# Cross attention in 8-bit steps: from tiles of 128 queries of one head to tiles of 64 queries of both heads of a pair

**Profile.** The page is one execution under the profiler, slowest core; times in us unless marked ns, Lnnn a source line. Parts: engine busy times, 40 slices in busy tenths (PEclk is TensorE's granted clock), DMA queues, the critical chain, the costliest instruction groups (busy, mean ns, idle before and its releaser), DMA issues.

```text
span 7583.4 us, 240693 instructions
## 1 busy us (share of the span) xinstructions
PE 6767.9 (89%) x62198; PEld 3955.8 (52%) x63237; DVE 6634.6 (87%) x12777; ACT 6109.1 (81%) x10587; POOL 5586.4 (74%) x6186
## 2 busy tenths in 40 slices
PE   4897799999998999899989998999899989994999
PEld 2444355555555555555555555555555555552676
DVE  4888899999999999999999999999999999994211
ACT  1443599999999999899999998999899989993222
POOL 0443588988888898889888888888898889881000
PEclk9998899999999999999999999999999999995999
DMA  2555555575557555755575556555655565553000
GB/s 73 166 167 167 114 115 113 114 131 114 113 113 130 113 113 116 126 113 113 116 128 113 114 115 126 113 113 117 126 113 114 115 127 114 116 113 79 3 3 3
DMA packets 2678474, 835.41 MB, mean 110 GB/s; under 512 B 2533398, under 2 KB 2652742, under 8 KB 2678118
## 3 DMA queue, kind: packets, MB, share of 16 engines
q1 hardware_dynamic: 2678246, 832.67, 53.8%
HBM read 125.86 MB, written 79.43 MB: 27 GB/s over the span
## 4 chain that ended last, share of the span: by engine, by line
DVE 34%; issue 29%; PE 16%; ACT 8%; DVEq 2%; ACTq 0%; DMA 0%; POOL 0%; SPq 0%; POOLq 0%
DVE MX L1075 31%; ACT R L889 8%; PE PS L781 4%; PE PS L676 3%; PE PS L666 3%; PE PS L797 3%; PE PS L685 1%; PE PS L789 1%; DVEq L1074 1%; DVE OA L1103 1%; DVE sm L1097 0%; DVEq L1103 0%; DVE BS L1085 0%; DVE BS L1087 0%; PE PS L760 0%
## 5 line engine op out<-in xcount | busy, mean ns | idle before, releaser
L1075 DVE TENSOR_REDUCE MX<-PS 128x1 f32<-128x482 f32 (+1 forms) x10037 | 5781.8, 648 | 155.2 <-PE PS L666 55.6
L889 ACT ACTIVATE R<-PS,BS 128x1024 uint8<-128x1024 f32 (+1 forms) x4784 | 5606.9, 1202 | 376.0 <-PE PS L676 267.2
L513 POOL TENSOR_SCALAR RB<-X 128x1024 bf16<-128x1024 uint8 x4784 | 4929.7, 1047 | 780.8 <-PE PS L685 575.5
L666 PE MATMUL PS<-arena,QP 128*128 (+1 forms) x10037 | 3645.7, 370 | 202.9 <-DVE MX L1075 154.4
L676 PE MATMUL PS<-arena,QP 128*128 x8529 | 2624.1, 379 | 186.0 <-issue 165.2
L685 PEld LDWEIGHTS PS<-VB,RB 128*128 128x128 bf16 x38272 | 1643.3, 96 | 740.8 <-DVEq L1105 173.3
L685 PE MATMUL PS<-VB,RB 128*128 128x16 bf16 x38272 | 1665.9, 170 | 132.8 <-DVEq L1105 101.1
L676 PEld LDWEIGHTS PS<-arena,QP 128*128 (+1 forms) x9568 | 916.9, 96 | 1191.6 <-issue 890.6
L666 PEld LDWEIGHTS PS<-arena,QP 128*128 (+1 forms) x10037 | 961.5, 96 | 968.2 <-issue 431.0
L889 ACT ACTIVATION_READ_ACCUMULATOR R<-PS,BS 128x1 f32 x4784 | 1048.2, 219 | 0.0
L1206 DVE SCALAR_TENSOR_TENSOR VS<-PS,VS 128x176 f32<-128x176 f32 x234 | 93.8, 401 | 418.7 <-ACT VS L915 418.7
(11 more groups left out here) (114 smaller groups left out, 2116.2 us busy)
## 6 DMA issues: line engine op xcount, KB each, us to landing
arena<-k_parts SPq DMA_DIRECT2D x96, 482.2 KB, 3.7
k_parts<-arena SPq DMA_DIRECT2D x45, 1024.0 KB, 6.4
X<-R SPq DMA_TRANSPOSE x2392, 3.1
VS<-v_values SPq DMA_DIRECT2D x45, 576.0 KB, 6.2
arena<-in_ctx SPq DMA_DIRECT2D x45, 512.0 KB, 7.0
v_values<-arena SPq DMA_DIRECT2D x45, 512.0 KB, 3.3
QP<-q_parts SPq DMA_DIRECT2D x9, 832.0 KB, 5.4
q_parts<-VS SPq DMA_DIRECT2D x13, 512.0 KB, 3.2
```

The costliest lines, as they stand in the source:

```text
L513: pool.tensor_scalar(RB[h][:, :].rearrange("w (b j q) -> w b j q", b=4, j=2), TT[s][:, at:at + CH // 2].bitcast(U8).rearrange("w (b q j) - ...
L666: nc.tensor.matmul(bank(4 + i % 3)[:, 0:n], QP[:, bass.ds(qb, P)], KT[:, bass.ds(kb + at, n)], start=True, stop=True).then_inc(a_ok, 1)
L889: nc.scalar.activation(R[k % RING][:, at:at + w], bank(2 * s, 2)[:, 0:w], ACT.Exp, bias=BS[:, hh, 0:1], scale=BS[:, hh, 1:2], accum_out=ZC ...
L1075: nc.vector.tensor_reduce(MX[:, par * DA + d:par * DA + d + 1], ap, axis=A_AXIS, op=ALU.max).then_inc(a_used, 1)
```

**Timings so far.**

| | us |
|---|---|
| time, median of 3 runs | 7585.21 |
| the profiled execution: time / span | 7585.2 / 7583.4 |
| PE busy (weight loads beside it) | 6767.9 (3955.8) |
| VectorE busy | 6634.6 |
| ScalarE busy | 6109.1 |
| GpSimd busy | 5586.4 |
| maxima, line 1075, x10037 | 5781.8 |
| exponentials, line 889, x4784 | 5606.9 |
| value matmuls, line 685, x38272 | 1665.9, their weight loads 1643.3 |

**Task.**

```python
# x (16,100,256), ctx (16,1444,256); 16 heads of 16; all 1600 queries see all 23104 keys
q = ((layernorm(x) @ Wq + bq).reshape(1, 1600, 16, 16)) / 4
k, v = split((ctx @ Wkv + bkv).reshape(1, 23104, 2, 16, 16))
q, k = fake_quantise(q, per query and head), fake_quantise(k, per key and head)    # 127 steps
v = fake_quantise(v, per head and column, over all keys)                           # 127 steps
attn = softmax(q @ k.T)                      # (16, 1600, 23104)
s = max(attn, axis=-1) / 255
attn = clip(round(attn / s), 0, 255) * s     # 255 steps of the row's maximum
x = x + (attn @ v) @ Wp + bp
x = x + experts(layernorm(x))                # 16 experts, 2 chosen, and a shared one
```

**Change tried.** An item is now 64 queries of both heads of a pair: columns 0 to 63 of its query tile are of head 0, 64 to 127 of head 1. 1600 queries are 25 such tiles, so 25 items per pair and 200 in all. The value matmul has 32 columns, the values of both heads, and VectorE takes from the result the 16 columns that belong to each half of the partitions. Keys, queries and values have a fixed place for even and one for odd pairs, GpSimd writes the quantised values straight into the other pair's place, and the copy is gone. A round is still two items; 25 rounds make two pairs, unrolled as rounds 0, 11, 12 and 24 and two loops between. Scales of the queries go through HBM to get into the new order.

```diff
+    Q64 = 64
+    T = NQ // Q64
+    MID = T // 2
-    NM = PAIRS * NT
+    NM = PAIRS * T // 2
-        VB = sb("VB", [P, VBLK * P], BF16)
-        VN = sb("VN", [P, VBLK * P], BF16)
+        VB = sb("VB", [P, 2 * VBLK * P], BF16)
...
         def all_rounds(eng, round_):
-            round_(0, 0, True)
-            with eng.Fori(1, NT) as t:
-                round_(0, t, False)
-            with eng.Fori(1, PAIRS) as p:
-                round_(p, 0, False)
-                with eng.Fori(1, NT) as t:
-                    round_(p, t, False)
+            def two_pairs(s, start):
+                round_(s, 0, 0, start)
+                with eng.Fori(1, MID - 1) as b:
+                    round_(s, b, 0, False)
+                round_(s, MID - 1, 0, False)
+                round_(s, MID, 0, False)
+                with eng.Fori(MID + 1, T - 1) as b:
+                    round_(s, b, 1, False)
+                round_(s, T - 1, 1, False)
+
+            two_pairs(0, True)
+            with eng.Fori(1, PAIRS // 2) as s:
+                two_pairs(s, False)
...
-            def maxima(item, kq, i):
-                kb, qb = kq
+            def maxima(item, side, qb, i):
                 at, n = a_span(i)
                 wait_above_zero(pe, a_used, a_free(item, i))
                 nc.tensor.matmul(bank(4 + i % 3)[:, 0:n], QP[:, bass.ds(qb, P)],
-                                 KT[:, bass.ds(kb + at, n)], start=True, stop=True).then_inc(a_ok, 1)
+                                 KT[:, side * NK + at:side * NK + at + n], start=True, stop=True).then_inc(a_ok, 1)
...
-            def values(g, s, c, hh):
+            def values(g, slot, side, c):
                 pe.wait_ge(rb_ok, g + 1)
                 for n in range(8):
-                    at = (c * 8 + n) * 32 + hh * HD
-                    last = nc.tensor.matmul(bank(7)[:, 0:HD], RB[s][:, n * P:n * P + P], VB[:, at:at + HD],
+                    at = side * (VBLK * P) + (c * 8 + n) * 32
+                    last = nc.tensor.matmul(bank(7)[:, 0:32], RB[slot][:, n * P:n * P + P], VB[:, at:at + 32],
                                             start=c == 0 and n == 0, stop=c == NC - 1 and n == 7)
                 last.then_inc(pv_ok, 1)
...
-                        if c % NEAR == 0:
-                            keys_b = copy_of(near_b, kb)
-                        if c % NEAR == 0 or c == NC - LEAD:
-                            keys_a = copy_of(near_a, ka) if ka is not kb else keys_b
...
-                pool.tensor_tensor(VN[:, bass.ds(t * (VG * P) + j * P, P)], VT[:, j * P:(j + 1) * P],
+                pool.tensor_tensor(VB[:, bass.ds(tile * (VG * P) + ((1 - side) * (VBLK * P) + j * P), P)], VT[:, j * P:(j + 1) * P],
                                    magic[:, 0:1].to_broadcast([P, P]), ALU.subtract).then_inc(vq_ok, 1)
...
-                nc.vector.tensor_scalar_mul(BS[:, hh, 1:2], nsq, -1.0)
+                nc.vector.tensor_scalar_mul(BS[:, u, 1:2], nsq, -1.0).then_inc(bias_ok, 1)
                 v.settle()
-                v.then(nc.vector.tensor_scalar(BS[:, hh, 0:1], sm[:, 2:3], nsq, LN255, ALU.mult, ALU.add))
-                dve.sem_inc(bias_ok, 1)
+                nc.vector.tensor_scalar(BS[:, u, 0:1], sm[:, 2:3], nsq, LN255, ALU.mult, ALU.add).then_inc(bias_ok, 1)
...
-            def heads_out(item, p, t, hh):
+            def heads_out(item, pair, tile):
                 v.settle()
                 dve.wait_ge(pv_ok, item * NC + NC)
-                v.then(nc.vector.tensor_scalar_mul(OA[:, bass.ds(t, 1), bass.ds(p * 32 + hh * HD, HD)].rearrange("q a n -> q (a n)"),
-                                                   bank(7)[:, 0:HD], sm[:, 4:5]))
-                dve.sem_inc(o_used, 1)
-
-            def take_values(p):
-                dve.wait_ge(vq_ok, p * (NT * VG) + NT * VG)
                 apart(dve)
-                nc.vector.tensor_copy(VB[:, :], VN[:, :]).then_inc(vb_ok, 1)
+                oa = OA[:, :, :].rearrange("q t n -> q (t n)")
+                for hh in range(2):
+                    rows = slice(hh * Q64, (hh + 1) * Q64)
+                    nc.vector.tensor_scalar_mul(oa[rows, bass.ds(tile * (PAIRS * HD) + pair * HD, HD)],
+                                                bank(7)[rows, hh * HD:(hh + 1) * HD], sm[rows, 4:5]).then_inc(o_used, 1)
```

More of the change, by code:

```diff
@@ L91, in build @@
     V_PIECES = 6
-    K_STEP = NK // (NT - 1)
-    K_WIDE = NK - (NT - 2) * K_STEP
-    KQ_IN = 16 * (NT - 1) + 16
+    Q64 = 64
+    T = NQ // Q64
+    MID = T // 2
+    K_PARTS = (MID - 2, MID - 1)
+    K_STEP = [NK // n for n in K_PARTS]
+    K_WIDE = [NK - (n - 1) * s for n, s in zip(K_PARTS, K_STEP)]
+    KQ_IN = [16 * n + 16 for n in K_PARTS]
     GA = NK // (NA // 3)
@@ L98, in build @@
     assert NK % (NA // 3) == 0 and 0 < A_WIDE[2] <= BANK and 2 * NC % TURN == 0
-    assert D == 256 and NC % 2 == 1 and TAIL > BANK and KL % 2 == 0 and NB == 46 and WL <= P and NC > LP + LEAD + 2 and NT > 1
-    VG = -(-NB // NT)
-    VBLK = VG * NT
-    NM = PAIRS * NT
+    assert D == 256 and NC % 2 == 1 and TAIL > BANK and KL % 2 == 0 and NB == 46 and WL <= P and NC > LP + LEAD + 2 and NQ % Q64 == 0 and T % 2 == 1 and MID > 2 and PAIRS % 2 == 0
+    VG = 2
+    VBLK = VG * T
+    VQ = 5
+    assert VBLK >= NB and VBLK % VQ == 0
+    NM = PAIRS * T // 2
     NX = E + 2
@@ L186, in build @@
         QAM, QRC = a0.take(H, F32, 4), a0.take(H, F32, 4)
+        QSC = a0.take(NT * H, F32, 4)
         KT = arena[:, 0:2 * NK * 2].bitcast(BF16)
@@ L224, in build @@
         vm_ok, vmx_ok = sem("vm_ok"), sem("vmx_ok")
-        kq_in, vs_in, vs_zero, vq_ok, vb_ok = (sem(n) for n in ("kq_in", "vs_in", "vs_zero", "vq_ok", "vb_ok"))
+        kq_in, vs_in, vs_zero, vq_ok = (sem(n) for n in ("kq_in", "vs_in", "vs_zero", "vq_ok"))
+        qs_ok, qs_out, qs_in = sem("qs_ok"), sem("qs_out"), sem("qs_in")
         vt_ok = sem("vt_ok")
@@ L235, in build, with place @@
         block = es.enter_context(nc.Block())
-        def next_round(m):
-            return (m + 1) // NT % PAIRS, (m + 1) % NT
         def all_rounds(eng, round_):
-            round_(0, 0, True)
-            with eng.Fori(1, NT) as t:
-                round_(0, t, False)
-            with eng.Fori(1, PAIRS) as p:
-                round_(p, 0, False)
-                with eng.Fori(1, NT) as t:
-                    round_(p, t, False)
+            def two_pairs(s, start):
[10 more added lines that the diff above has]
+                two_pairs(s, False)
+        def place(s, b, side, k):
+            if isinstance(b, int):
+                i = 2 * b + k
+                if i >= 2 * T:
+                    i, s = i - 2 * T, (s + 1) % (PAIRS // 2)
+                if i < 0:
+                    i, s = i + 2 * T, s - 1
+                side = i // T
+                return s * 2 + side, side, i - side * T
+            return s * 2 + side, side, b * 2 + (k - side * T)
         POS = 2 * NC
@@ L381, in _, with load_keys_piece, load_queries @@
             sp.wait_ge(vmx_ok, 1)
[L383 to L390, removed]
+            def load_keys_piece(of, side, i):
+                step, wide = K_STEP[1 - side], K_WIDE[1 - side]
+                sp.dma_start(KT[:, bass.ds(side * NK + i * step, wide)],
+                             Kd[bass.ds(of, 1), :, bass.ds(i * step, wide)].rearrange("a r n -> r (a n)")).then_inc(kq_in, 16)
+            def load_queries(of, side):
+                sp.dma_start(QP[:, side * T * P:(side + 1) * T * P],
+                             Qd[bass.ds(of, 1), :, :, :].rearrange("a r t n -> r (a t n)")[:, 0:T * P]).then_inc(kq_in, 16)
             def load_values_piece(of, i):
@@ L408, in turn_bytes, with round_ @@
                                        R[s][:, :].bitcast(BF16)).then_inc(turned[s], 16)
-            def round_(p, t, start):
-                m = p * NT + t
+            def round_(s, b, side, start):
+                m = s * T + b
                 for k in range(TURNS):
-                    if isinstance(t, int) and t == 0:
-                        if k == 2:
-                            sp.wait_ge(vq_ok, p * (NT * VG) + NT * VG)
+                    for u in range(2):
+                        pair, sd, tile = place(s, b, side, u)
+                        if not isinstance(tile, int) or tile != 0:
+                            continue
+                        at = -(-u * NC // TURN) + 2
+                        if k == at:
+                            sp.wait_ge(vq_ok, pair * VBLK + VBLK)
                             apart(sp)
[L417 to L420, removed]
+                        if 0 <= k - at < V_PIECES:
+                            load_values_piece((pair + 1) % PAIRS, k - at)
+                        if k == at + V_PIECES:
+                            sp.wait_ge(b_ok, pair * (T * NC) + 1)
                             apart(sp)
-                            load_queries(p + 1, (p + 1) % PAIRS)
-                    elif k == 1:
-                        sp.wait_ge(kq_in, p * KQ_IN + (t * 16 + 32))
```

(156 more changed lines are left out.)

81 lines of the change are left out of this document (44 added, 37 removed).

**Effect.** Run time went down by 4.1%.

The kernel takes 7271.43 us (median of 4 runs, 7270.91 to 7273.03) beside 7584.91 us before in the same job: ratio 0.9588, 95% interval 0.9571 to 0.9604.

A forecast was written before the change was run, and what follows sets the result against it. The prediction took VectorE as tightest in attention, so time goes by items: 7585 us less 230 us for eight fewer items, with the copy's gain and the extra operation's cost cancelling, gives 7355 us, range 7322 to 7390.

The forecast's parts named there:

- eight fewer: Attention stage: 25 items to a pair where there were 26, each 28.7 us, so 230 us less.
- I let these two cancel: Whole kernel: at most 26 us gained from the copy against an estimated 32 us for VectorE's extra operation, counted as nothing.
- the missing copy of the values: Change of pair: the copy goes, for which TensorE waited 3.3 us each time, at most 26 us gained in all.
- one more small operation per item on VectorE: VectorE's output, written in two halves: one more operation of 0.16 us in 200 items, an estimated 32 us lost.
- the 1.94 us that are left: VectorE, a stretch of 59 us less 57.06 of maxima: time for six small operations of each of two items, 0.16 us each.
- Straight code at a change of pair: Change of pair: straight code, entered more often there, widens the range upwards; no size of its own given.
- The rival that would have ended near 7610 us: TensorE's value matmuls: 16 more columns don't hide, 7 ns each, about 260 us lost; chance of slower 0.03.

**Why the prediction had the right side and too small a gain.**

The main cause of the 313 us is the one that was forecast: 200 items in place of 208, in a stage in which VectorE sets the pace item by item. The traces have 208 items of 28.60 us before, so eight fewer are 229 us; 230 us were forecast. That VectorE sets the pace is shown by two runs. Before, VectorE waited for the end of its own operation twice per item, behind the bias and behind the output, and the change dropped both waits. With them put back into the kernel after, it took 7351.8 us, 80 us more; with them dropped from the kernel before, it took 7491.9 us, 93 us less.

The step that failed is the balance of everything else, "I let these two cancel". It set the gain from the missing copy of the values, at most 26 us, against one more small operation per item on VectorE, 32 us. It put at nothing, without naming them, VectorE's two dropped waits and the key addresses of TensorE's matmuls, which went from registers to constants; and it took the new loop structure for a loss. The two terms it did set against each other were both mis-sized, and that they cancel is not what happened: 8 us against 52.

- The dropped waits, put at nothing, are worth 80 us in the kernel after and 93 us in the kernel before. In steps from start to start, the wait behind the bias costs about 0.31 us an item and the one behind the output 0.12 us. VectorE's maxima alone keep it busy for 57.06 of 59 us before, so there is no place to hide these waits. The forecast divided the 1.94 us that are left among twelve small operations; four idle gaps of 0.22 to 0.23 us, which stand in the timeline of the kernel before, were 0.9 us of it.
- The register work of TensorE was left out of the sum. With key addresses through registers put back, the kernel took 7311.0 us, 40 us more. In the trace most of TensorE's waits for its own instructions hide behind VectorE, but at one place of every second item VectorE then waits for 0.17 us.
- The operation was under-sized: 0.26 us an item and not 0.16, or 52 us and not 32. The step from the output's first write to the second maximum behind it is 1.16 us with two writes and 0.90 with one, when no wait stands there, and 1.28 and 1.02 us with the wait.
- The copy was over-sized, as far as the runs go. With a copy put back into the kernel after, it took 7279.3 us, 8 us more, though TensorE waited 23.7 us for it. A wait that ends last at one point need not be time that its removal gives back: in the kernel after, GpSimd then waits for the values from HBM, and TensorE for GpSimd.
- Straight code at a change of pair was feared to cost, and "widens the range upwards". It was the other way: the outer loop jumps back 2 times and not 6, and a jump back stops TensorE for about 5 us. With two pairs to a trip in the kernel before, it took 7571.9 us, 13 us less.

Taken singly, these add up to 229 + 80 + 40 + 8 + 13 - 52 = 318 us, beside 313 measured; each was moved alone, so they needn't meet exactly. The traces, which count every microsecond once, give 229 us for the items that are gone, 48 us for shorter items and 35 us for changes of pair.

The rival that would have ended near 7610 us, wider value matmuls that don't hide, fell: with 16 columns instead of 32 the kernel took 7271.1 us, the same. Eight of them take 0.35 us at either width, and their weight loads 0.45 us. The 7 ns that the rival gave to each matmul are found only once in a group of eight. The Trainium skill, page TensorE: Matmul & The Clock Gate, section "Wait — 56ns, not 53.3ns?", says that the start of one matmul is never less than about 25 ns behind that of another however few the columns; by that floor 16 and 32 columns would cost the same even without the loads. No run here shows the floor: 0.35 us for eight are 44 ns each, with a weight load for each of them.

The Trainium skill, page Perfetto Trace Analysis, section "Optimizing Scalar/DVE Operations", says of the fixed overhead of a VectorE operation that its profiled latency is about twice the time the engine is busy, since the acknowledgement of the write overlaps with the next instruction. In this case's trace the bias operation of 0.20 us has a step of 0.12 us when nothing waits for its end, which agrees in kind, and one of 0.42 us when VectorE waits for it and signals.

**What to carry to other kernels.**

Where an engine is busy 97% of a stage, list what stands between two of its main operations, start to start: every wait for its own result there is paid, times the number of items (here two gaps of 0.22 to 0.23 us cost 0.43 us an item), and an operation that signals by itself cost less than a wait and a separate signal. Price an operation that is added by a step of its own kind, not by a mean over unlike ones. Read the pace from steps between like instructions and not from shares of the chain, which in a tight ring of engines need not name the one that sets the pace: here 44% for TensorE and 24% for VectorE, with VectorE the one that couldn't lose 0.4 us. And size the removal of a wait by what would end next at that point, not by its length.

**What the runs showed of the hardware that wasn't expected.**

A jump back of the outer loop stopped TensorE for 5.2 us, and its weight loads for 5.5 us, in the kernel before near 3834 us, at a place where the profile shows no wait for another engine ("issue"). VectorE stood still beside it for 5.5 us and ScalarE for 6.6 us. At one of the two jumps back that are left in the kernel after, near 5104 us, the longest such wait is 4.7 us. That it is the loading of code is not shown; where the jump was removed, it went too.

The copy of 6,400 bf16 elements in place took 1.83 us (median), that of 6,656 elements into another tile 2.30 us.

Two small operations of VectorE on different halves of the partitions did not overlap with each other, nor with the maximum behind them. The two output writes, of 64 partitions and 0.23 us each, have steps of 0.25 and 0.27 us to what follows; one write of all 128 partitions, of 0.22 us, has a step of 0.14 us where VectorE doesn't wait. Why is not shown.
